# Merged score and bias products, and a residual added by VectorE from the projection's bank

### What does this kernel compute?

```python
def spike(x):
    return jnp.floor(jnp.clip(x, 0.0, 4.0) + 0.5)

def _L0_attn_ref(x, Wqkv, gamma, beta, Wproj, bproj):      # x: (16, 256, 128)
    xs = spike(x)
    qkv = jnp.einsum('bnc,dc->bnd', xs, Wqkv)
    mu, var = qkv.mean(axis=(0, 1)), qkv.var(axis=(0, 1))
    qkv = (qkv - mu) * jax.lax.rsqrt(var + EPS) * gamma + beta
    qkv = qkv.reshape(B, N, 3, H, hd).transpose(2, 0, 3, 1, 4)      # H = 8, hd = 16
    q, k, v = spike(qkv[0]), spike(qkv[1]), spike(qkv[2])
    attn = spike(jnp.einsum('bhnd,bhmd->bhnm', q, k))
    out = jnp.einsum('bhnm,bhmd->bhnd', attn, v) * scale
    out = spike(out.transpose(0, 2, 1, 3).reshape(B, N, C))
    return jnp.einsum('bnc,dc->bnd', out, Wproj) + bproj

h = _L0_tok_ref(x, ...)
h = h + _L0_attn_ref(_layernorm(h, axis=-1), ...)
h = h + _L0_ffn_ref(_layernorm(h, axis=-1), ...)      # router, top 2 of 32 experts
```

### What does the change do?

Scores: two products of 256 columns into the two halves of a bank become one of 512. Values and projection: the bias, two products of 128 columns at the end of each tile's sum, becomes one of 256 columns that opens the bank. Projection: the identity product with `h_all` goes. ScalarE's copy of the bank goes, and VectorE instead adds the bank to `h_all` in place, after the values of the step, and it is this addition that now signals `h2_made`. `KEEP` goes from 1 to 0.

```diff
@@ -53,7 +53,7 @@
 
 PACE = 4
 FILL = (2, 6, 14, 2, 12)
-KEEP = 1
+KEEP = 0
 WARM = {0: (3, 6), 1: (3, 7), 2: (2, 7)}
 GR = 4
 UNROLL = 16
@@ -529,11 +529,12 @@
 
             def values(b):
 
+                pe.matmul(bank[5][:, 0:S].rearrange("p (t c) -> p t c", t=TPB), onesb[0:3, :],
+                          bv3[:, :].rearrange("p (a c) -> p a c", a=1).to_broadcast([3, TPB, C]), start=True, stop=False)
                 for t in range(TPB):
                     for part in range(3):
-                        pe.matmul(bank[5][:, t * C:(t + 1) * C], xsT[:, bass.ds(b * S + t * P, P)],
-                                  vT3[:, part, :], start=(part == 0), stop=False)
-                    last = pe.matmul(bank[5][:, t * C:(t + 1) * C], onesb[0:3, :], bv3[:, :], start=False, stop=True)
+                        last = pe.matmul(bank[5][:, t * C:(t + 1) * C], xsT[:, bass.ds(b * S + t * P, P)],
+                                         vT3[:, part, :], start=False, stop=(t == TPB - 1 and part == 2))
                 last.then_inc(sem("v_out"), 1)
 
 
@@ -546,10 +547,8 @@
 
                     after(pe, sem(f"att_made{half}"), 4 * b + (q - 1))
                     g = 32 * (2 * half + i)
-                    for par in range(2):
-                        last = pe.matmul(bank[2 * half + i][:, par * S:(par + 1) * S],
-                                         kT[g:g + 32, v, c * P:(c + 1) * P], qh[g:g + 32, v, par, :],
-                                         start=True, stop=True, tile_position=(g, 0))
+                    last = pe.matmul(bank[2 * half + i][:, :], kT[g:g + 32, v, c * P:(c + 1) * P],
+                                     qh[g:g + 32, v].rearrange("p j s -> p (j s)"), start=True, stop=True, tile_position=(g, 0))
                     last.then_inc(sem(f"scored{half}"), 1)
 
             def warm(s, to=None):
@@ -616,14 +615,13 @@
                 if live(b):
                     pe.wait_ge(sem("oT_made"), b + 1)
                     pe.wait_ge(sem("v_read"), upto(b + 3))
+                    both = bank[5][:, 0:S].rearrange("p (t c) -> p t c", t=TPB)
+                    pe.matmul(both, onesb[0:3, :], bp3[:, :].rearrange("p (a c) -> p a c", a=1).to_broadcast([3, TPB, C]),
+                              start=True, stop=False)
                     for t in range(TPB):
                         for part in range(3):
-                            pe.matmul(bank[5][:, t * C:(t + 1) * C], oT[:, v, t * P:(t + 1) * P], prT3[:, part, :],
-                                      start=(part == 0), stop=False)
-                        pe.matmul(bank[5][:, t * C:(t + 1) * C], onesb[0:3, :], bp3[:, :], start=False, stop=False)
-                        last = pe.matmul(bank[5][:, t * C:(t + 1) * C], ident[:, :],
-                                         h_all[:, bass.ds(b * TPB + t, 1), :].rearrange("p a c -> p (a c)"),
-                                         start=False, stop=True)
+                            last = pe.matmul(bank[5][:, t * C:(t + 1) * C], oT[:, v, t * P:(t + 1) * P], prT3[:, part, :],
+                                             start=False, stop=(t == TPB - 1 and part == 2))
                     last.then_inc(sem("proj_out"), 1)
                 b, w = s - 3, (u - 3) % RR
                 if live(b):
@@ -798,11 +796,6 @@
                     act.activation(qi[:, v, :], bank[4][:, 0:S], ACT.Relu, scale=bn_a[:, 0:1], bias=bn_bh[:, 0:1])
                     act.activation(ki[:, v, :], bank[4][:, S:2 * S], ACT.Relu, scale=bn_a[:, 1:2], bias=bn_bh[:, 1:2])\
                         .then_inc(sem("qk_read"), 1)
-                b = s - 2
-                if live(b):
-                    hold(act, sem("proj_out"), b + 1)
-                    act.activation(h_all[:, bass.ds(b * TPB, TPB), :].rearrange("p t c -> p (t c)"), bank[5][:, 0:S], ACT.Copy)\
-                        .then_inc(sem("h2_made"), 1)
                 if live(s):
                     att_upper(s, u % 2, 2)
                 if isinstance(s, int) and s == 0:
@@ -1163,6 +1156,11 @@
                 b, v = s, u % 2
                 if live(b) and not (isinstance(b, int) and b == 0):
                     values(b, v)
+                b = s - 2
+                if live(b):
+                    dve.wait_ge(sem("proj_out"), b + 1)
+                    h = h_all[:, bass.ds(b * TPB, TPB), :].rearrange("p t c -> p (t c)")
+                    dve.tensor_tensor(h, bank[5][:, 0:S], h, ALU.add).then_inc(sem("h2_made"), 1)
                 b, w = s - 4, (u - 4) % RR
                 if live(b):
                     dve.wait_ge(sem("topi_made"), b + 1)
```

### What does the profiler show before the change?

The page is one execution under the profiler, slowest core; times in us unless marked ns, Lnnn a source line. Parts: engine busy times, 40 slices in busy tenths (PEclk is TensorE's granted clock), DMA queues, the critical chain, the costliest instruction groups (busy, mean ns, idle before and its releaser), DMA issues.

```text
span 444.7 us, 13681 instructions
## 1 busy us (share of the span) xinstructions
PE 367.6 (83%) x3253; PEld 289.8 (65%) x3254; DVE 313.3 (70%) x1408; ACT 248.5 (56%) x664; POOL 254.6 (57%) x303
## 2 busy tenths in 40 slices
PE   2299977787888999999999636999999999999600
PEld 2177755565564456666666414999999999999500
DVE  5646655464687579999997563677877777787557
ACT  1033322222225689998995413777777777787344
POOL 5777777777731002666767770466666666676700
PEclk9999999998999899999995556999999999999955
DMA  2146664645558000111111611233323323221079
GB/s 70 52 120 197 195 194 124 193 121 148 173 163 204 1 2 8 46 51 44 43 43 52 237 55 49 78 95 95 91 78 88 84 82 86 79 49 27 0 271 296
DMA packets 49858, 45.38 MB, mean 102 GB/s; under 512 B 7591, under 2 KB 45076, under 8 KB 49696
## 3 DMA queue, kind: packets, MB, share of 16 engines
q1 hardware_dynamic: 41664, 30.14, 23.1%
q0 software_dynamic: 8160, 14.84, 10.9%
HBM read 32.16 MB, written 14.81 MB: 106 GB/s over the span
## 4 chain that ended last, share of the span: by engine, by line
PE 37%; issue 17%; DVE 16%; POOL 12%; DMA 11%; DVEq 4%; ACT 1%; POOLq 1%; SPq 1%; ACTq 0%
PE bank L689 8%; DMA grams_mem<-in_L_tok_emb,ids 7%; POOL grams_mem L375 6%; PE bank L700 4%; PE bank L471 4%; POOL results L432 3%; PE bank L550 3%; DVEq L1262 3%; POOL regions L422 3%; PE bank L481 2%; DVE gramsT_mem L1269 2%; PE bank L590 2%; DMA regions<-row_mem,slot 2%; PE bank L493 2%; PE bank L624 2%
## 5 line engine op out<-in xcount | busy, mean ns | idle before, releaser
L432 POOL DMA_INDIRECT results<-row_mem,pair_i x95 | 93.3, 983 | 61.3 <-issue 37.2
L375 POOL DMA_INDIRECT grams_mem<-in_L_tok_emb,ids x96 | 90.9, 947 | 33.2 <-issue 25.0
L689 PE MATMUL bank<-row_mem,wr 128*128 128x128 f32 x760 | 103.2, 280 | 0.1
L689 PEld LDWEIGHTS bank<-row_mem,wr 128*128 128x128 f32 x760 | 94.9, 196 | 0.9 <-issue 0.9
L846 ACT ACTIVATE gramsT_mem<-bank,wr 128x128 f32<-128x128 f32 x190 | 59.3, 363 | 40.3 <-PE bank L689 40.3
L1269 DVE SCALAR_TENSOR_TENSOR gramsT_mem<-bank,wr,gramsT_mem 128x128 f32<-128x128 f32 x190 | 57.9, 346 | 31.6 <-issue 30.3
L422 POOL DMA_INDIRECT regions<-row_mem,slot x64 | 62.2, 972 | 27.2 <-issue 16.5
L854 ACT ACTIVATE wr<-wgu_mem 128x516 f32 x95 | 60.0, 632 | 0.5 <-issue 0.4
L700 PE MATMUL bank<-wd,gramsT_mem 128*128 x380 | 59.5, 279 | 0.8 <-DVE row_mem L1282 0.7
L700 PEld LDWEIGHTS bank<-wd,gramsT_mem 128*128 128x128 f32 x380 | 50.1, 192 | 2.7 <-issue 1.5
L1075 DVE TENSOR_SCALAR att_mem<-bank 128x512 bf16<-128x512 f32 x64 | 43.9, 685 | 9.7 <-PE bank L550 8.9
(11 more groups left out here) (230 smaller groups left out, 659.8 us busy)
## 6 DMA issues: line engine op xcount, KB each, us to landing
grams_mem<-regions SPq DMA_DIRECT2D x95, 66.0 KB
wgu_mem<-in_L_ffn_Wg SPq DMA_DIRECT2D x16, 256.0 KB
wgu_mem<-in_L_ffn_Wu SPq DMA_DIRECT2D x16, 256.0 KB
wd<-in_L_ffn_Wd SPq DMA_DIRECT2D x16, 256.0 KB
wgu_mem<-results SPq DMA_DIRECT2D x8, 512.0 KB, 7.3
regions<-pad_row SPq DMA_DIRECT2D x1, 2112.0 KB, 11.7
att_mem<-in_L_ffn_bd SPq DMA_DIRECT2D x1, 2048.0 KB, 8.1
out_h<-h_all SPq DMA_DIRECT2D x8, 256.0 KB, 5.2
```

The source lines that it names most:

```text
L375: pool.indirect_dma_start(grams[:, u, n, :], None, emb[n], bass.IndirectOffsetOnAxis(ap=ids[:, i, n:n + 1], axis=0))\
L432: pool.indirect_dma_start(results, bass.IndirectOffsetOnAxis(ap=pair_i[:, u, :], axis=0), yy[:, u % YR, :], None, bounds_check=NPAIR - 1, ...
L689: last = pe.matmul(gu_bank[u % 4][:, c * P:(c + 1) * P], wr[:, u % WR, c * P:(c + 1) * P], xgT[:, u % 2, :], start=True, stop=True)
```

### How fast was the old version?

| What | before |
|---|---|
| time, median of 3 runs (lowest to highest) | 445.53 us (444.86 to 445.84) |
| the profiled execution's own time | 446.51 us |
| span in the profile | 444.7 us |
| TensorE busy over the span | 367.6 us (83%) |
| VectorE busy | 313.3 us (70%) |
| ScalarE busy | 248.5 us (56%) |
| GpSimd busy | 254.6 us (57%) |
| TensorE's mean granted clock | 0.921 of full speed |

### What was predicted before the run?

VectorE was taken to bound full steps after the change: +3.5 us there, +0.5 us for TensorE's wait, -2.1 us in early steps, sum +1.9 us. Forecast 447.4 us, range 444.0 to 450.2.

### Faster or slower?

The kernel now needs 5.7% more time.

The changed kernel takes 469.80 us, the median of 4 runs (469.28 to 471.16), against 445.19 us for the kernel before on the same chip (444.47 to 445.84, 4 runs). The ratio is 1.0567 with a 95% interval of 1.0539 to 1.0595: 24.6 us slower. Ratios leave out a run that is more than 1.5% above the fastest of its kernel; medians and spreads are of all runs. The profiled execution took 469.28 us over a span of 467.4 us, and TensorE's mean granted clock fell from 0.921 to 0.827.

The account below looks back on a forecast made before the run.

Parts of the forecast that it names:

- The side: Whole kernel: predicted slower than the kernel before, chance 0.58, against 0.24 for faster and 0.18 for within 0.2%.
- VectorE's load: Full attention steps, s = 5 to 15: VectorE sets the step, from 6.13 to about 6.45 us, +3.5 us in all.
- the 1.1 us taken from TensorE: Attention step: dropped identity products 0.66 us; with the kept product, merged biases and merged scores about 1.1 us less TensorE work.
- VectorE's addition: Attention step: a new VectorE addition of 256 columns from a bank, occupying some 0.34 us.
- the statistics that wait for its result: VectorE in the attention step: waiting for the addition's result adds about 0.06 us.
- The wait for the addition: TensorE's values of the next sequence wait for VectorE behind the fourth round: a few hundredths a step, say +0.5 us.
- The early steps: Bounded by TensorE alone: gain about 0.9 us in s = 2 and s = 3, 0.3 in s = 4, together -2.1 us.
- The other side: VectorE's dense records hide gaps; full steps stay at 6.1 us or fall, early ones gain: 443.0 us; faster had chance 0.24.

### Why was the prediction wrong?

The prediction was 447.4 us with a range of 444.0 to 450.2; the kernel took 469.80 us. The side was right, but for a reason that covers only a small part of it: the cause of nearly the whole loss was missed.

- **What was taken for granted: that TensorE keeps its full clock.** The sum priced a step by VectorE's load, 6.45 us, and so treated the 1.1 us taken from TensorE as harmless slack. This is the step that failed. With the residual on VectorE, TensorE was covered for only 5.12 and 4.54 us of two steps of 6.16 and 6.42 us, its granted clock fell from 1.00 to 0.50 at about 163 us, and a full step went from 6.13 to 8.68 us: TensorE, no longer VectorE, was the bound, covered for 8.31 us of it. This is the main cause. It is shown by adding work: with six products that nobody reads, put where TensorE had been waiting, the clock stayed at a mean of 0.96 over these 13 steps instead of 0.59, and the kernel took 449.81 us instead of 469.80. The Trainium skill, in "TensorE: Matmul & The Clock Gate", Part 1, says of the clock that "the default state is throttled, and activity releases the throttle". The same part of that page of the Trainium skill names two states, 1.2 and 2.4 GHz. The trace agrees on the levels: 1.00 (2.4 GHz) and 0.50 (1.2 GHz), with values between where a stretch holds both, as the 0.93 of the step from 157.23 to 163.65 us, which is at 1.00 up to 162.4 and at 0.50 from 162.8. What releases the throttle is less plain in the traces, as the first point under the last heading shows.

- **VectorE's addition was priced right, what follows it too low.** The addition was put at 0.34 us from start to start, plus 0.06 for the statistics that wait for its result, and the step at 6.45 us. Measured with the clock held by the added products, the addition occupied 0.33 us and the wait of the statistics 0.12, VectorE was covered for 6.53 us, and the step was 6.66 us. With the addition ahead of the fourth round, where the statistics needn't wait for it (they begin 0.07 us after the instruction ahead of them, as in the kernel before), a step at full clock was 6.36 us. So by itself this mechanism costs about 0.2 to 0.5 us a step, and the kernel with the clock held ended 0.73% above the one before, inside the predicted range.

- **The wait for the addition was named and mis-sized.** TensorE's wait for the freed bank was put at "a few hundredths a step". It was 1.04 and 1.41 us in the two steps ahead of the fall of the clock, and 7.1 us in 11 waits between 150 and 240 us. The addition stands in VectorE's order behind the clipping of the fourth round and the values, about 0.7 us, and takes 0.4. The prediction counted only what the wait adds to the length of a step, and not that TensorE stands still meanwhile. It isn't what the clock hangs on alone: with the addition moved ahead, the waits for it were 0.31 and 0.68 us, the clock fell in the same step and the kernel took 459.28 us. The Trainium skill, in "TensorE: Matmul & The Clock Gate", section "A second HAM failure mode: psum-queue depth-cycling", tells of a kernel in which short and frequent idle times between groups of products let the clock go back and forth between its two levels. The trace with the addition moved ahead is like it: pauses of 0.47 and 0.68 us came before the fall, and the clock was back at 1.00 from 202.43 to 208.79 us.

- **The early steps did not gain.** The first two were to fall by 0.9 us each. By the marks used here they took 6.36 and 5.55 us in the kernel before:

```profile
153.41:159.77 6.36, 6.36 (x72) 3.46 (x69) 4.33 (x16) 4.56 (x10) 0.00 (x0) 1.00 0.01 4
159.77:165.32 5.55, 5.55 (x67) 3.59 (x65) 4.46 (x17) 5.54 (x14) 0.00 (x0) 1.00 0.01 3
```

With the residual back on TensorE and the products merged they took 5.62 and 5.44 us, and with VectorE's addition moved ahead 5.61 and 5.59. So the room was 0.7 to 0.9 us for the two together, not 1.8. In the kernel as changed the wait for the addition took it (6.16 and 6.42 us), and from the third step on the clock was at half (8.46 us against 6.33).

- **The other side, VectorE having hidden gaps so that the steps stay at 6.1 us, is refuted:** at a held clock they were 6.66 us.

- **The parts of the change pull against each other.** With the residual put back on TensorE and ScalarE and everything else as changed, the kernel took 444.49 us, a ratio of 0.9918 (0.9868 to 0.9968), but three of its ten runs took 451.29 to 455.88 us at a lower mean clock. With the residual's new path alone it took 485.71 us (2 runs), 1.0892. The whole change is less slow than its worst part, since the merged products and the dropped one leave TensorE less to do at half clock: 8.68 against 9.78 us a step, of which the kept product is 0.34 and the projection's merged bias 0.33 us.

What stays open: whether the clock hangs on the total work of a step or on where the pauses lie. The run with the added products changed both at once. The one with the addition ahead left TensorE's work as it was and shortened one pause: in the step in which the clock fell, TensorE was idle for 1.14 us in place of 1.88, in two pauses as in the kernel after. Neither of the two simple measures orders the traces. In the kernel after, a step with a pause of 1.04 us, covered for 5.12 of 6.16 us, kept the full clock; with the residual's new path alone the clock fell in a step whose one pause was 0.87 us, covered for 5.82 of 6.69 us; and with the added products it held through pauses of 0.57 us in steps covered for 6.09 of 6.66 us, yet fell once (8.43 us). How the 0.5 us a step that are left at a held clock divide beyond the 0.33 and 0.12 us is not shown either: the 6.36 us are one step, and by the same marks the full steps of the kernel before spread from 6.03 to 6.61 us.

### What carries over to other kernels?

Before taking work from TensorE in a stage where it is the bound, ask what it will do with the time: if another engine becomes the bound, TensorE idles, and its clock may halve, after which it is the bound again with a longer step than it began with (here 6.13, then 8.68 us). Every product then takes longer (the six of the queries and keys 1.46 us in place of 0.83), so a change that hands work from TensorE to an engine that is equally full (VectorE had under 0.1 us free of 6.13) should be tried together with something that keeps TensorE at work, and never be judged by busy sums alone. Where an engine frees a bank for another, try that instruction early in its order: moved ahead of one round's clipping, the addition gave back 10.5 us here (469.80 to 459.28).

### What did the runs show of the hardware that was not expected?

- A TensorE whose records cover whole steps can stay at half clock: with the addition ahead, the four steps from 161.86 to 194.37 us are covered without a gap (the last for 8.18 of 8.18 us) at a clock of 0.50, while the kernel before, covered for 80.19 of 80.19 us in its 13 steps, holds 1.00. Covered time of records is no measure of what brings the clock back.
- The clock can fall with no long idle time ahead of it: with the addition moved ahead, TensorE's longest pause before the fall was 0.68 us, in a step of which its records cover 4.45 of 5.59 us; with the residual put back it fell after one of 0.56 us. A pause of 1.04 us in the kernel after left it at 1.00.
- At full clock the two score products of 512 columns in a round take about as long from start to the next group as four of 256: 0.32 us (156.20 to 156.52, kernel after) against 0.36, 0.33 and 0.32 us (188.62 to 188.98, 189.82 to 190.15, 193.16 to 193.48, kernel before). Merging them was worth at most 0.04 us a round.
- A kernel that sometimes loses its clock has a spread of its own: with the merged products kept and the residual put back, the fastest run had 440.08 us at a mean clock of 0.923 and the slowest 455.88 us at 0.871, and the ratio's interval is a whole per cent wide.
